# Second weight's blocks loaded from another queue, and its integers laid out densely, in an eight-core fused FFN kernel

## The diff under test

The second weight's blocks are now loaded from ScalarE's DMA queue: the first two at part 9 of the stream, each later one when ScalarE has waited for the multiplication that frees its buffer. ScalarE's conversion of a block, and with it that wait, now stands one part behind the multiplication (scaled_at + 1) instead of two. SyncE keeps the loads of w, x and the later ones, with no w2 loads and no waits for w2_scaled between them. The integers are kept as [P, NQ, C, BANK]: each chunk of 512 columns is contiguous, where before two chunks were interleaved element by element; the multiplication writes them contiguously and reads w2_raw with a stride of two elements, and TensorE reads its 512 columns contiguously.

```diff
--- before.py
+++ after.py
@@ -65,6 +65,7 @@
     x_after = [range(0 if i == 0 else x_by[i - 1], x_by[i]) for i in range(len(x_by))]
     A_AT = 12
     DOWN_AT = 12
+    W2_AT = 9
 
 
     pieces = [("top", 0), ("top", 1)]
@@ -105,7 +106,7 @@
         y = sb("y", [P, NT, (NQ - 1) * BANK], F32, NT * (NQ - 1) * BANK * 4)
         quarter_bytes = C * BANK * 2
         w2_at = base[0]
-        w2_ints = sb("w2_ints", [P, NQ, PAIRS, BANK, 2], BF16, NQ * quarter_bytes)
+        w2_ints = sb("w2_ints", [P, NQ, C, BANK], BF16, NQ * quarter_bytes)
         w2_raw = sb("w2_raw", [P, 2, PAIRS, P, 2], F32, 2 * C * P * 4)
         w2_scale = sb("w2_scale", [P, D], F32, D * 4)
         ring_at = base[0]
@@ -207,12 +208,6 @@
             def load_x(c):
                 sp.dma_start(x_raw[:, c, :], x_turned[c]).then_inc(x_loaded[c], DMA)
 
-            def load_w2(j):
-                if j >= 2:
-                    sp.wait_ge(w2_scaled, j - 1)
-                sp.dma_start(w2_raw[:, j % 2, :, :, :].rearrange("p g n i -> p (g n i)"), w2[j]
-                             ).then_inc(w2_loaded[j % 2], DMA)
-
             load_w(0)
             load_x(0)
             load_w(1)
@@ -224,13 +219,8 @@
                 for c in x_after[i]:
                     load_x(c)
                 load_w(i)
-            load_w2(0)
-            load_w2(1)
-            for i in range(len(x_after) - RAW, STREAM):
-                if i + RAW < STREAM and i + RAW >= len(x_after):
-                    load_w(i + RAW)
-                if piece_at.get(i, ("", 0))[0] == "mult" and piece_at[i][1] + 2 < NB:
-                    load_w2(piece_at[i][1] + 2)
+            for i in range(len(x_after), STREAM):
+                load_w(i)
             for t in range(NT):
                 sp.wait_ge(y_done, 3 * NT + t + 1)
                 sp.dma_start(x_again[t][:, :], x[t * P:(t + 1) * P, :]).then_inc(x_again_loaded[t], DMA)
@@ -285,10 +275,16 @@
                     wait_used(act, i - SPLIT)
                 copy(w_split[:, i % SPLIT, 0, :], w_raw[:, i % RAW, :], ACT.Copy).then_inc(w_high_ready, 1)
 
+            def load_w2(j):
+                act.dma_start(w2_raw[:, j % 2, :, :, :].rearrange("p g n i -> p (g n i)"), w2[j]
+                              ).then_inc(w2_loaded[j % 2], DMA)
+
             def w2_round(j):
                 q, m = divmod(j, PER_Q)
                 act.wait_ge(w2_scaled, j + 1)
-                ints = w2_ints[:, q, :, m * P:(m + 1) * P, :]
+                if j + 2 < NB:
+                    load_w2(j + 2)
+                ints = w2_ints[:, q, :, m * P:(m + 1) * P]
                 copy(ints, ints.bitcast(I16), ACT.Copy).then_inc(w2_ready, 1)
 
             def take_y(q, t):
@@ -310,6 +306,9 @@
                 if i < len(x_after):
                     for c in x_after[i]:
                         x_high(c)
+                if i == W2_AT:
+                    load_w2(0)
+                    load_w2(1)
                 if i == A_AT:
                     act.wait_ge(a_loaded, DMA)
                     copy(a_halves[:, :, 0, :], a_raw[:, :, :], ACT.Copy).then_inc(a_high_ready, 1)
@@ -321,10 +320,10 @@
                         for t in range(NT):
                             take_y(q, t)
                 for j in range(NB):
-                    if scaled_at[j] + 2 == i:
+                    if scaled_at[j] + 1 == i:
                         w2_round(j)
             for j in range(NB):
-                if scaled_at[j] + 2 >= STREAM:
+                if scaled_at[j] + 1 >= STREAM:
                     w2_round(j)
             early_ints(0)
             early_ints(1)
@@ -387,8 +386,9 @@
             def w2_mult(j):
                 q, m = divmod(j, PER_Q)
                 step.settle()
-                v.tensor_tensor(w2_ints[:, q, :, m * P:(m + 1) * P, :].bitcast(I16), w2_raw[:, j % 2, :, :, :],
-                                w2_inverse[:, :].unsqueeze(1).unsqueeze(3).to_broadcast([P, PAIRS, P, 2]), ALU.mult
+                ints = w2_ints[:, q, :, m * P:(m + 1) * P].bitcast(I16).rearrange("p (g i) n -> p g i n", i=2)
+                v.tensor_tensor(ints, w2_raw[:, j % 2, :, :, :].rearrange("p g n i -> p g i n"),
+                                w2_inverse[:, :].unsqueeze(1).unsqueeze(1).to_broadcast([P, PAIRS, 2, P]), ALU.mult
                                 ).then_inc(w2_scaled, 1)
 
             def y_top(t):
@@ -557,7 +557,7 @@
                 else:
                     pe.wait_ge(o_taken, n - 3)
                 for c in range(C):
-                    last = mm(out_bank(n)[:, :], y_turned[t][:, c, :], w2_ints[:, q, c // 2, :, c % 2],
+                    last = mm(out_bank(n)[:, :], y_turned[t][:, c, :], w2_ints[:, q, c, :],
                               start=c == 0, stop=c == C - 1)
                 last.then_inc(o_done, 1)
```

## What the kernel has to compute

```python
def cond(x, weight, lora_A, lora_B_w, labeler_index):
    result = einsum('bsd,od->bso', x, weight)
    low = einsum('bsd,bdr->bsr', x, lora_A[labeler_index])
    return result + einsum('bsr,or->bso', low, lora_B_w) * 0.5

def quantize(v):                       # per row, symmetric int8
    scale = clip(max(abs(v), axis=-1, keepdims=True), 1e-8, None) / 127.0
    return clip(round(v / scale), -128, 127), scale

def ffn(y, weight):
    w_int, w_scale = quantize(weight)
    y_int, y_scale = quantize(y)
    return matmul(y_int, w_int.T) * y_scale * w_scale.T

out = x + ffn(cond(x, ...), L0_ffn_weight)
```

## Where the time went without the edit

| what | value |
|---|---|
| median of 3 runs (lowest to highest) | 280.18 us (277.54 to 280.91) |
| the profiled execution | 279.31 us, span 277.5 us on the slowest core |
| spans of the 8 cores | 271.9 to 277.5 us |
| TensorE matmuls (PE) | 256.8 us busy (93%), 1138 instructions |
| VectorE (DVE) | 185.7 us busy (67%), 216 instructions |
| ScalarE (ACT) | 96.1 us busy (35%), 123 instructions |
| GpSimd (POOL) | 20.9 us busy (8%), 29 instructions |
| product with w2 (PE, L560) | 58.3 us busy, 256 matmuls |
| hardware DMA queue q1 | 17424 packets, 47.19 MB, 56.6% of the 16 engines' span |

### Its profile

One profiled execution on the slowest core, in us unless ns is written; L12 is line 12 of the kernel. 1 busy time (PEld: TensorE's weight loads), 2 busy tenths in 40 slices (PEclk: granted clock), 3 DMA queues, 4 the chain that ended last, 5 costly groups with the idle time before them and its releaser, 6 DMA issues.

```text
span 277.5 us, 2957 instructions; the slowest of 8 cores (271.9 to 277.5 us)
## 1 busy us (share of the span) xinstructions
PE 256.8 (93%) x1138; PEld 182.3 (66%) x1138; DVE 185.7 (67%) x216; ACT 96.1 (35%) x123; POOL 20.9 (8%) x29
## 2 busy tenths in 40 slices
PE   2999999999999998959999769989989999999993
PEld 2788886688888876747878548768777544444441
DVE  1484649798869939859689497699876544444432
ACT  3464532445353524354324435522734310000000
POOL 0320003012011101020110110110000000000000
PEclk9999999999999999997999979999999999999998
DMA  7999964583784953946947938734269511122222
GB/s 135 293 318 281 318 207 113 185 270 81 222 264 90 270 174 76 312 144 177 272 119 217 268 84 231 223 85 142 80 181 276 188 64 63 65 76 76 78 76 76
DMA packets 17518, 47.64 MB, mean 172 GB/s; under 512 B 2080, under 2 KB 2080, under 8 KB 14944
## 3 DMA queue, kind: packets, MB, share of 16 engines
q1 hardware_dynamic: 17424, 47.19, 56.6%
q0 software_dynamic: 80, 0.26, 0.3%
HBM read 43.25 MB, written 4.19 MB: 171 GB/s over the span
## 4 chain that ended last, share of the span: by engine, by line
PE 43%; DVE 34%; DMA 20%; issue 1%; ACT 1%; SPq 0%; ACTq 0%
PE bank L560 21%; DMA w_raw<-w 19%; DVE w_ints L390 12%; DVE w_split L356 7%; DVE w_part L377 6%; PE bank L477 5%; PE bank L479 5%; PE bank L478 5%; DVE w_inverse L385 5%; PE bank L516 3%; DVE y_part L396 2%; PE bank L546 1%; DVE w_scale L383 1%; DMA x_raw<-x_turned 1%; PE bank L486 1%
## 5 line engine op out<-in xcount | busy, mean ns | idle before, releaser
L477 PE MATMUL bank<-w_split,x_split 128*128 128x512 f32 x252 | 100.7, 400 | 9.1 <-DVE w_split L356 8.9
L479 PE MATMUL bank<-w_split,x_split 128*128 128x512 f32 x252 | 99.4, 395 | 0.0
L478 PE MATMUL bank<-w_split,x_split 128*128 128x512 f32 x252 | 99.3, 394 | 0.0
L286 ACT ACTIVATE w_split<-w_raw 128x512 fp32r<-128x512 f32 x68 | 42.6, 629 | 103.9 <-DMA w_raw<-w 93.8
L477 PEld LDWEIGHTS bank<-w_split,x_split 128*128 128x128 f32 x252 | 48.0, 190 | 23.3 <-DVE w_split L356 12.2
L560 PE MATMUL bank<-w_ints,y_turned 128*128 128x512 bf16 x256 | 58.3, 387 | 0.0
L356 DVE TENSOR_TENSOR w_split<-w_raw,w_split 128x512 fp32r<-128x512 f32 x64 | 43.0, 673 | 22.2 <-ACT w_split L286 21.9
L479 PEld LDWEIGHTS bank<-w_split,x_split 128*128 128x128 f32 x252 | 48.1, 191 | 10.4
L478 PEld LDWEIGHTS bank<-w_split,x_split 128*128 128x128 f32 x252 | 48.2, 191 | 9.8
L377 DVE TENSOR_REDUCE w_part<-w_raw 128x128 f32<-128x2048 f32 x16 | 36.6, 2285 | 25.8 <-DMA w_raw<-w 25.8
L560 PEld LDWEIGHTS bank<-w_ints,y_turned 128*128 128x128 bf16 x256 | 24.3, 96 | 32.6
(11 more groups left out here) (42 smaller groups left out, 71.9 us busy)
## 6 DMA issues: line engine op xcount, KB each, us to landing
w_raw<-w SPq DMA_DIRECT2D x68, 256.0 KB, 4.9
w_raw<-w SPq DMA_DIRECT2D x16, 1024.0 KB, 7.3
x_raw<-x_turned SPq DMA_DIRECT2D x16, 256.0 KB, 6.5
x_again<-x SPq DMA_DIRECT2D x4, 1024.0 KB, 6.8
out<-result SPq DMA_DIRECT2D x16, 256.0 KB, 2.5
labels<-label SPq DMA_DIRECT2D x1, 0.5 KB, 6.1
a_raw<-lora_a,a_row POOLq DMA_INDIRECT x1, 6.9
```

The costliest lines, as they stand in the source:

```text
L286: copy(w_split[:, i % SPLIT, 0, :], w_raw[:, i % RAW, :], ACT.Copy).then_inc(w_high_ready, 1)
L477: mm(bank[:, :], x_split[:, t, 0, c, :], w_split[:, s, 0, :], start=c == 0, stop=False)
L478: mm(bank[:, :], x_split[:, t, 0, c, :], w_split[:, s, 1, :], start=False, stop=False)
L479: return mm(bank[:, :], x_split[:, t, 1, c, :], w_split[:, s, 0, :], start=False, stop=False)
```

## Forecast, written ahead of the run

TensorE was taken to set the pace ahead of the tail, waiting 8.9 us mostly for w_split from VectorE. A 6 us gain less 3.5 us made 2.5 us, 280.2 to 277.7 us, with a range of 271.0 to 284.5 us.

## Timing with the edit

Run time went up by 2.1%.

The changed kernel took 285.79 us (median of 4 runs, 284.62 to 287.15) against 280.38 us for the kernel before (277.54 to 280.91): ratio 1.0206, 95% interval 1.0153 to 1.0258. It is slower, clear of the noise; whether by more than 2% the interval leaves open. In some executions the cores of one die or of both show a lower granted clock and run longer; the ratios, and the averages of spans further down, leave these executions out.

What follows compares the result with a forecast made beforehand.

Steps and rivals of the forecast that it cites:

- 6 us gained: Loads of w2's blocks: started beside w's small loads, the 1 MB block lands 1 us sooner, returning most of about 6 us.
- 3.5 us lost: ScalarE's conversion, one part earlier, delays the next w_split high half: 0.9 us in eight pairs, up to 7 us, half counted.
- nothing for the dense layout: Product with w2 (L560): strided operand already at 0.228 us a matmul, like dense ones; VectorE's element count unchanged; no gain.
- The loop: VectorE, multiplication j through the load of block j+2 to multiplication j+2: 17.1 us, 0.9 us over TensorE's 16.2.
- The forecast's own worst case: Shared queues make w's chunks land 1 us or more later, ScalarE's early wait costs its full 7 us: 287 us.

## Looking back

### Why the prediction was wrong

The forecast was 277.7 us, between 271.0 and 284.5. Measured were 285.79 us, 2.06% over the kernel before. The forecast had three terms: 6 us gained because a w2 block in a queue of its own lands sooner, 3.5 us lost because ScalarE converts one part earlier, nothing for the dense layout. The first is the step that failed: the block landed no sooner, and moving the loads cost time instead of saving it. The second left out the issue of the load, and the third had the wrong size.

**The main cause, outright.** A conversion of 1.91 us and the issue of a load, set on ScalarE ahead of the next w_split high half, stretched each pair of w2 blocks on VectorE from 4.47 to 5.72 us, and that pair lies in the loop that sets the pace of the stream. With the early conversion alone, everything else as in the kernel with the dense layout, the ratio to the kernel before rose from 0.9942 to 1.0059; with a copy of 0.31 us on ScalarE ahead of the conversion, to 1.0133; the whole change had 1.0206. In the span averaged over the cores these first two steps are 2.8 and 1.4 us, 4.2 of the 6.2 us that the change lies above the layout alone. The last 2.0 us came with the loads in ScalarE's queue. Less the 1.9 us that the layout gained, that is the 4.3 us by which the change is longer than the kernel before on this scale (282.0 against 277.7 us).

**The block in its own queue landed no sooner.** This term made the forecast a gain: 1 us sooner, most of 6 us back. With the loads in ScalarE's queue and the conversion left late, the second block of each pair, for which the chain waits, landed after 8.26 us where one queue had 7.75, and the mean span was 2.7 us longer. The same comparison with the early conversion in both kernels (the change against the kernel with the copy) gave 7.27 against 6.75 us. w's chunks landed as before, 4.31 us in both kernels of that comparison. The Trainium skill states under "DMA: Bandwidth & Descriptors", section "Issuing engines are not separate DMA queues", that transfers begun by different engines run on the same 16 DMA engines and interleave, and that only the time to initiate them is saved. The landing times here agree with it in that the second queue brought the block no sooner. Here not even issue time was saved: it moved from SyncE, which had it to spare, to ScalarE, which had not.

The changed kernel's own landing times, 6.4 us for blocks and 4.4 for chunks on its slowest core, against 7.3 and 4.9 before, look like the sooner landing that was hoped for. But with the early conversion in one queue the slowest core had 6.5 and 4.4 us as well. The shorter landing comes with the early conversion and is not a gain of the queue. Why it comes is open: about three chunk loads ran beside the block in the kernel before and after (3.1 and 3.2 on average).

**The loop was drawn through the wrong block.** The prediction went from the first multiplication of a pair through the load of block j+2 to the first of the next, 17.1 us. The chain of waits goes from the second multiplication through block j+3, its load, its maximum and both multiplications of the next pair. One turn took 18.9 us in the kernel before, against 16.2 us of TensorE. The step between the two multiplications is thus part of the loop.

**ScalarE's delay: half of it was counted, and for the conversion that came near, by luck.** It was put at 0.9 us a pair, up to 7 us in all, and half of it was taken to be absorbed by the next multiplication, which left 3.5 us. The size was right: 5.39 - 4.47 = 0.92 us for the conversion. The early conversion alone cost 2.8 us of mean span, near the 3.5. But the next multiplication absorbed nothing, as the pair grew by the full 0.92 us. It was the load that gave time back: in the profiled executions a turn took 19.25 us with the late and with the early conversion, since the second block landed after 7.75 and after 6.83 us. The loss showed ahead of these turns, where the first took 19.2 instead of 18.4 us, and behind the last multiplication, from where the stream took 15.1 instead of 13.7 us to its end.

The issue of the load was left out of the forecast. In the changed kernel the six pairs with a load took 5.77 us, 0.38 us over the 5.39, and the last, without one, 5.40 us. The instruction is 0.33 us long, and the conversion starts 0.38 us after it. From the kernel before to the changed one the seven pairs behind the first grew by 8.7 us together. The last multiplication ended 6.1 us later (203.2 against 197.1 us, mean of the cores), as the blocks landed sooner: in the five middle turns VectorE waited 6.88 instead of 7.46 us from the end of the multiplication to the block's maximum.

**The dense layout was given nothing and gained.** The term rested on L560's 0.228 us a matmul being about that of the first product's 0.226. But those are of another type, so they say nothing of the stride. Dense, the same 256 matmuls take 55.7 instead of 58.3 us, 0.218 us each, on each core with all its matmuls recorded; alone it brought the ratio to 0.9942. The Trainium skill says under "SBUF — State Buffer", in the note on SBUF cachelines, that consecutive accesses within one 16-byte line get full bandwidth, and that a stride of up to 8 bf16 elements is free. The measured 2.6 us for a stride of two differ from it, and the measurement decides.

**What the clock adds.** The windows of the changed kernel's core 0 (us, PE busy and matmuls, granted clock, DMA share, GB/s) show TensorE coming back from a stop at half its clock:

```profile
124.00:126.00 2.00, 0.00 (x0) 1.00 0.28 106
126.00:128.00 2.00, 0.25 (x1) 0.64 0.00 0
128.00:130.00 2.00, 2.00 (x5) 0.50 0.52 131
130.00:132.00 2.00, 2.00 (x6) 0.50 0.45 97
132.00:134.00 2.00, 2.00 (x7) 0.66 0.47 99
134.00:136.00 2.00, 2.00 (x11) 1.00 0.84 352
```

TensorE stood still for 4.4 us, the clock fell to 0.50 of full speed, that is 1.2 GHz, and for six microseconds 5 to 7 matmuls went through every 2 us instead of 11. Outside the product with w2, PE was busy 3.2 us longer than before (257.4 - 55.7 against 256.8 - 58.3). How much of that reaches the end was not measured apart.

**What stays open.** The second queue's share, 2.0 us by one pair of kernels and 2.7 by another, has a standard error of 0.9 and 0.6 us. The 2.0 us also hold the 0.18 us a pair by which the issue held ScalarE up longer than the copy that stood in for it. Where the queue's share arises is seen in one profiled execution of each kernel: the second block of a pair lands 0.5 us later in both comparisons. Why it does is not shown. The forecast's own worst case, 287 us by w's chunks landing later and the full early wait, was near the measured time, but not for its reasons: the chunks landed no later, the full wait of the pair did come and was in part given back, and the layout took about 2 us off.

### What to carry to other kernels

When an in-order engine gets a wait and a long operation one step earlier, look for what stands behind them in its order and who waits for that; on the loop that sets the pace such a delay comes back at each turn (here 1.30 us more in the pair made the turn 0.72 us longer), though the engine that causes it is idle 65% of the time. Draw the loop from the chain of waits, not from the program, and for a pair of buffers try it through either of them. In this kernel a second DMA queue was no second path: move loads only where their issue or their wait is in the way, and to an engine on whose order nothing urgent depends.

### What the runs showed of the hardware

- A bf16 operand read with a stride of two elements cost 387 ns a matmul of 512 columns in the trace, the contiguous one 379 ns; in throughput 0.228 against 0.218 us.
- The issue of a 1 MB load took 0.33 us of ScalarE's order, 0.38 us from its start to that of the operation behind it; the same issue on GpSimd was an instruction of 0.56 us, and the block landed after 8.0 us.
- With w's chunks in SyncE's queue and the 1 MB blocks in ScalarE's, the block that VectorE waited for landed 0.5 us later than with all loads in one queue (8.26 against 7.75 us, and 7.27 against 6.75 us with the early conversion).
- VectorE reading float32 with a stride of two and writing contiguous int16 took 2283 ns for 2048 elements, against 2280 ns with the contiguous read.
